# The near bias of four heads moved from GpSimd's multiplies to TensorE's sums, with a rewritten expert selection and shared MLP

### Which function is being tuned?

```python
q = (layernorm(x) @ Wq).reshape(B, S, H, D).transpose(0, 2, 1, 3)
k, v = ...                                    # from ctx @ Wkv
scores = einsum('bhsd,bhkd->bhsk', q, k) + rel_bias[buckets].transpose(2, 0, 1)[None]
out = einsum('bhsk,bhkd->bshd', softmax(scores), v).reshape(B, S, E)
x = x + out @ Wo
xf = layernorm(x)
scores = sigmoid(xf @ gate_weight.T)
sfc = scores + e_score_correction_bias
group_scores = sfc.reshape(T, 8, 4).max(-1)   # the 4 best of 8 groups stay
masked = where(smask, sfc, 0.0)
_, topk_idx = top_k(masked, 6)
tw = 2.5 * take_along(scores, topk_idx) / sum
routed = sum over the chosen experts of tw * down(silu(gate(xf)) * up(xf))
shared_out = (silu(xf @ shared_gate_w.T) * (xf @ shared_up_w.T)) @ shared_down_w.T
x = x + routed + shared_out
```

### What was edited?

- Pairs 1 and 7 of the eight pairs of heads (heads 2, 3, 14, 15) get their near bias from TensorE: the bias itself, not its exponential, is split into three bf16 parts, and three products with the identity add them to the scores in PSUM before the exponential. These pairs lie in the odd chunks of the first and the last eight of each batch. GpSimd multiplies for the other six pairs. The tables are built and stored in the projection stage, three bf16 tables of four heads beside one f32 table of twelve.
- The selection finds the best four groups with the max and match-replace instructions in place of pairwise comparisons; TensorE copies the selection mask to PSUM, and four short scans in place of one long one number the chosen experts. The steps of it are placed anew.
- The shared MLP of the tail works on the whole batch with hidden units on the partitions (512 columns a product), so the transposes of the hidden rows, their copies, and VectorE's copies of the result go; ScalarE copies the result.

```diff
+PE_PAIRS = (1, 7)
+POOL_PAIRS = tuple(i for i in range(H // 2) if i not in PE_PAIRS)
+HP, HB = 2 * len(POOL_PAIRS), 2 * len(PE_PAIRS)
...
+ON_POOL = [2 * (k // 8) + k % 2 in POOL_PAIRS for k in range(CH)]
...
+        def skew(name, at, src, width):
+            dst = bass.AP(tensor=sc[name].tensor, offset=at * P * (DIAG + P), ap=[[P * (DIAG + P), width], [DIAG + P + 1, P], [1, DIAG]])
+            sp.dma_start(dst, src.rearrange("h (o i) -> h o i", o=1).to_broadcast([width, P, DIAG])).then_inc(self.out, 16)
+
+        for at, h, width in runs(POOL_PAIRS):
+            skew("diag", at, self.ediag[h:h + width, :], width)
+        sp.wait_ge(self.dve, DIAG_SPLIT)
+        for p in range(3):
+            for at, h, width in runs(PE_PAIRS):
+                skew("diagb", p * HB + at, self.dparts[h:h + width, p, :], width)
...
+    def split_diagonals(self, v):
+        dve, dparts, drest = self.dve, self.dparts, self.drest
+        v.wait_ge(self.act, 1)
+        v.tensor_copy(dparts[:, 0, :], self.pd).then_inc(dve, 1)
+        v.wait_ge(dve, 5)
+        v.tensor_sub(drest[:, :], self.pd, dparts[:, 0, :]).then_inc(dve, 1)
+        v.wait_ge(dve, 6)
+        v.tensor_copy(dparts[:, 1, :], drest[:, :]).then_inc(dve, 1)
+        v.wait_ge(dve, 7)
+        v.tensor_sub(drest[:, :], drest[:, :], dparts[:, 1, :]).then_inc(dve, 1)
+        v.wait_ge(dve, 8)
+        v.tensor_copy(dparts[:, 2, :], drest[:, :]).then_inc(dve, 1)
...
-            sp.wait_ge(tables.out, 80)
+            sp.wait_ge(tables.out, 16 * (len(runs(POOL_PAIRS)) + 3 * len(runs(PE_PAIRS)) + 4))
             sp.dma_start(near[:, :, :], sc["diag"][:, :, P - 1:P - 1 + NEAR_W].rearrange("h k j -> k h j")).then_inc(c["near_in"], 16)
+            for p in range(3):
+                sp.dma_start(nearb[:, p, :, :], sc["diagb"][p, :, :, P - 1:P - 1 + NEAR_W].rearrange("h k j -> k h j")).then_inc(c["near_in"], 16)
...
-RT_CHOOSE_ON = {k: 2 for k in (1, 2, 3, 4, 6, 7, 8, 9)}
+RT_CHOOSE_ON = {1: 2, 2: 1, 3: 1, 4: 2, 6: 1, 7: 1, 8: 2, 9: 1}
...
-TAIL_CHOOSE_ON, TAIL_CHOOSE, TAIL_CHOOSE_STEPS, TAIL_COUNT_LAST = {0: 6, 1: 4, 2: 3, 3: 3}, range(14, 19), 4, 19
+TAIL_CHOOSE_ON, TAIL_CHOOSE, TAIL_CHOOSE_STEPS, TAIL_COUNT_LAST = {0: 4, 1: 3, 2: 2, 3: 2}, range(14, 18), 4, 18
...
-        up = [b[:, :].rearrange("p (c i) -> p c i", c=2) for b in st_[0:2]]
-        back, down = st_[2][:, 0:SI].rearrange("p (c q) -> p c q", q=P), [b[:, 0:E] for b in sp_[0:2]]
+        m_sel = flat_m[:, 2 * P:3 * P]
+        up, down = [(st_[0], st_[1]), (st_[2], sp_[0])], [b[:, :].rearrange("p (t e) -> p t e", e=E) for b in sp_[1:3]]
...
+        pieces = [("up", 0, 0), ("up", 0, 1)]
+        for n in range(1, B):
+            pieces += [("up", n, 0), ("down", n - 1, 0), ("up", n, 1), ("down", n - 1, 1)]
+        pieces += [("down", B - 1, 0), ("down", B - 1, 1)]
...
-                step(lambda: v.tensor_scalar(sig[:, :, :], ex[:, :, :], 1.0, None, ALU.add))
-                yield
-                step(lambda: v.reciprocal(sig[:, :, :], sig[:, :, :]))
+                step(lambda: v.reciprocal(sig[:, :, :], ex[:, :, :]))
                 yield
                 step(lambda: v.tensor_tensor(sfc[:, :, :], sig[:, :, :], each(ebias[:, :]), ALU.add))
                 yield
                 step(lambda: v.tensor_reduce(gmax[:, :, :], groups(sfc[:, :, :]), X, ALU.max))
                 yield
-
-                gi = last1(gmax[:, :, :]).to_broadcast([P, TB, NG, NG])
-                gj = gmax[:, :, :].rearrange("p t (o g) -> p t o g", o=1).to_broadcast([P, TB, NG, NG])
-                step(lambda: v.tensor_tensor(gcmp[:, :, :, :], gj, gi, ALU.is_gt),
-                     lambda: v.tensor_tensor(geq[:, :, :, :], gj, gi, ALU.is_equal))
+                step(*[lambda t=t: v.max(gtop[:, t, :], gmax[:, t, :]) for t in range(TB)])
                 yield
-                step(lambda: v.tensor_tensor(geq[:, :, :, :], geq[:, :, :, :],
-                                             earlier[:, :, :].rearrange("p (o i) j -> p o i j", o=1).to_broadcast([P, TB, NG, NG]), ALU.mult))
+                step(lambda: v.memset(gtop[:, :, TOPG:8], SENT))
                 yield
-                step(lambda: v.tensor_tensor(gcmp[:, :, :, :], gcmp[:, :, :, :], geq[:, :, :, :], ALU.add))
+                step(*[lambda t=t: v.match_replace(gleft[:, t, :], gtop[:, t, :], gmax[:, t, :], 2 * SENT) for t in range(TB)])
                 yield
-                step(lambda: v.tensor_reduce(rank[:, :, :], gcmp[:, :, :, :], X, ALU.add))
-                yield
-                step(lambda: v.tensor_scalar(rank[:, :, :], rank[:, :, :], float(TOPG), None, ALU.is_lt))
-                yield
-                step(lambda: v.tensor_tensor(cand[:, :, 0:NE].rearrange("p t (g s) -> p t g s", s=GS), groups(sfc[:, :, :]),
-                                             last1(rank[:, :, :]).to_broadcast([P, TB, NG, GS]), ALU.mult))
+                step(lambda: v.scalar_tensor_tensor(cand[:, :, 0:NE].rearrange("p t (g s) -> p t g s", s=GS),
+                                                    last1(gleft[:, :, :]).to_broadcast([P, TB, NG, GS]), 1.5 * SENT,
+                                                    groups(sfc[:, :, :]), ALU.is_lt, ALU.mult))
...
-                step(lambda: v.tensor_scalar(sel[:, :, :], left[:, :, 0:NE], 1.5 * SENT, None, ALU.is_lt))
+                step(lambda: v.tensor_scalar(selb[:, 0:TB, :], left[:, :, 0:NE], 1.5 * SENT, None, ALU.is_lt),
+                     lambda: v.scalar_tensor_tensor(wgt[:, :, 0:NE], left[:, :, 0:NE], 1.5 * SENT, sig[:, :, :], ALU.is_lt, ALU.mult))
                 yield
-                step(lambda: v.tensor_copy(selb[:, 0:TB, :], sel[:, :, :]),
-                     lambda: v.tensor_tensor(wgt[:, :, :], sel[:, :, :], sig[:, :, :], ALU.mult),
-                     lambda: v.tensor_tensor_scan(flat(nth[:, :, :]), flat(sel[:, :, :]), flat(nil[:, :, :]), 0.0, ALU.add, ALU.add))
-                yield
-                step(lambda: v.tensor_reduce(wsum[:, :], wgt[:, :, :], X, ALU.add),
-                     lambda: v.tensor_scalar(pairs[u][:, :, :, 1].bitcast(I32), nth[:, :, :], ybase[:, b:b + 1], None, ALU.add))
-                yield
-                step(lambda: v.tensor_scalar(wsum[:, :], wsum[:, :], 1e-20, None, ALU.add))
+                step(lambda: v.tensor_reduce(wsum[:, :], wgt[:, :, :], X, ALU.add))
                 yield
                 step(lambda: v.reciprocal(winv[:, :], wsum[:, :]))
                 yield
-                step(lambda: v.scalar_tensor_tensor(pairs[u][:, :, :, 0], wgt[:, :, :], SCALE,
+                step(lambda: v.scalar_tensor_tensor(pairs[u][:, :, :, 0], wgt[:, :, 0:NE], SCALE,
                                                     winv[:, :].rearrange("p (t o) -> p t o", o=1).to_broadcast([P, TB, NE]), ALU.mult, ALU.mult))
                 assert done[0] == R_CHOSEN, done
...
                 step(lambda: v.tensor_tensor(key[:, :, :], m_cnt[:, 0:TB, :], each(carry[:, :]), ALU.add))
+                step(*[lambda t=t: v.tensor_tensor_scan(rows_i[u][:, t, :], m_sel[:, t * NE:(t + 1) * NE], first_row[:, :],
+                                                        float(b * S * TOPK + t * TOPK), ALU.add, ALU.add) for t in range(TB)])
                 yield
                 step(lambda: v.tensor_tensor(carry[:, :], carry[:, :], m_cnt[:, TB, :], ALU.add),
-                     lambda: v.tensor_tensor(key[:, :, :], key[:, :, :], sel[:, :, :], ALU.mult))
-                assert done[0] == R_COUNTED + 1, done
+                     lambda: v.tensor_tensor(key[:, :, :], m_sel.rearrange("p (t e) -> p t e", e=NE), key[:, :, :], ALU.mult))
+                assert done[0] == R_COUNTED, done
                 yield
...
+            def gate_tanh(b, i):
+                s.wait_ge(r["up"].sem, r["up"].value(b, i + 1))
+                s.wait_ge(r["h"].sem, r["h"].value(b - 1, 2 * i + 2))
+                s.activation(sg[i], up[i][0][:, :], ACT.Tanh, scale=0.5).then_inc(r["silu"].sem, 1)
+
+            def shared_out(b, i):
+                s.wait_ge(r["dn"].sem, r["dn"].value(b, i + 1))
+                s.copy(acc[:, b, 2 * i:2 * i + 2, :], down[i]).then_inc(r["base"].sem, 1)
...
-                h_ = 4 * g + 2 * two
+                h_ = 2 * POOL_PAIRS.index(2 * g + two)
                 g_.wait_ge(c["ex"].sem, c["ex"].value(n, 2 * k + 2))
                 g_.tensor_tensor(pr[k % 4][:, :, lo:hi], pr[k % 4][:, :, lo:hi], near[:, h_:h_ + 2, at:at + hi - lo],
                                  ALU.mult).then_inc(c["mul"].sem, 1)
...
-                    t.matmul(st_[m % 3][:, :], ks[0:KS, n % 2, h_, kb * P:(kb + 1) * P], qs[0:KS, n % 2, h_, :],
-                             start=True, stop=True).then_inc(c["st"].sem, 1)
+                    last = t.matmul(st_[m % 3][:, :], ks[0:KS, n % 2, h_, kb * P:(kb + 1) * P], qs[0:KS, n % 2, h_, :],
+                                    start=True, stop=ON_POOL[k])
+                    if not ON_POOL[k]:
+                        lo, hi, at = near_range(kb)
```

(139 more changed lines are left out.)

64 lines of the change are left out of this document (27 added, 37 removed).

### Where does the old version spend its time?

The page is one execution under the profiler, slowest core; times in us unless marked ns, Lnnn a source line. Parts: engine busy times, 40 slices in busy tenths (PEclk is TensorE's granted clock), DMA queues, the critical chain, the costliest instruction groups (busy, mean ns, idle before and its releaser), DMA issues. The chain is left out here.

```text
span 1323.8 us, 23346 instructions
## 1 busy us (share of the span) xinstructions
PE 1120.8 (85%) x5411; PEld 637.5 (48%) x5412; DVE 872.6 (66%) x2094; ACT 585.5 (44%) x1499; POOL 722.2 (55%) x721
## 2 busy tenths in 40 slices
PE   4599466999888788787867898979999999999967
PEld 1355211333333333232323365658788887888723
DVE  4466376988989898989873446435555555555856
ACT  1245104667565657565656331234444444444400
POOL 0010003666588897989798855425555555555510
PEclk9889757999999999999998798979999999999978
DMA  6968994774837575765221493558555555555699
GB/s 147 178 240 275 225 107 81 90 112 42 117 78 169 87 153 103 133 124 116 87 88 61 168 415 99 203 170 286 171 165 164 167 171 168 168 165 165 217 373 371
DMA packets 121330, 219.08 MB, mean 165 GB/s; under 512 B 19673, under 2 KB 95024, under 8 KB 118084
## 3 DMA queue, kind: packets, MB, share of 16 engines
q1 hardware_dynamic: 97068, 157.39, 49.9%
q0 software_dynamic: 19968, 56.67, 12.1%
q10 hardware_dynamic: 4224, 4.19, 0.9%
HBM read 126.81 MB, written 95.56 MB: 168 GB/s over the span
## 5 line engine op out<-in xcount | busy, mean ns | idle before, releaser
L678 DVE TENSOR_REDUCE at_nm<-at_s 128x1 f32<-128x512 f32 x512 | 323.4, 680 | 74.1 <-PE at_s L1118 70.6
L1055 POOL TENSOR_TENSOR at_pr<-at_pr,weights 128x436 f32<-128x436 f32 (+1 forms) x256 | 286.9, 1122 | 129.3 <-ACT at_pr L947 124.5
L947 ACT ACTIVATE at_pr<-at_st 128x512 f32<-128x512 f32 x512 | 276.4, 597 | 177.7 <-PE at_st L1132 176.6
L1455 POOL DMA_INDIRECT y<-ex_y,ex_wi x224 | 220.3, 983 | 195.0 <-issue 111.5
L1118 PE MATMUL at_s<-weights 96*128 96x512 bf16 x512 | 206.8, 410 | 42.8 <-DVE at_nm L678 20.2
L1547 PE MATMUL ex_up<-weights,ex_xT 128*128 x896 | 236.0, 386 | 5.6 <-issue 5.6
L1070 POOL DMA_INDIRECT slots<-rt_rows,rt_slots x192 | 192.0, 1000 | 54.3 <-issue 39.5
L1132 PE MATMUL at_st<-weights 111*128 111x512 bf16 x512 | 197.7, 396 | 13.0 <-DVE rt_carry L934 11.0
L1547 PEld LDWEIGHTS ex_up<-weights,ex_xT 128*128 128x128 f32 x896 | 168.2, 191 | 41.5 <-issue 20.0
L1143 PE MATMUL at_o<-at_pr,at_vt 128*32 128x512 f32 x1024 | 143.2, 632 | 51.1 <-POOL at_pr L1055 51.1
L1476 ACT ACTIVATE ex_sg<-ex_up 128x128 f32<-128x128 f32 x224 | 62.1, 277 | 210.8 <-PE ex_up L1547 210.8
(11 more groups left out here) (162 smaller groups left out, 1297.3 us busy)
## 6 DMA issues: line engine op xcount, KB each, us to landing
ex_x<-slots SPq DMA_DIRECT2D x224, 160.0 KB, 2.3
weights<-parts SPq DMA_DIRECT2D x192, 128.0 KB, 7.5
weights<-y SPq DMA_DIRECT2D x16, 1536.0 KB, 12.8
parts<-pr_parts SPq DMA_DIRECT2D x8, 1536.0 KB, 5.7
weights<-in_experts SPq DMA_DIRECT2D x8, 1536.0 KB, 21.2
slots<-rt_padrow SPq DMA_DIRECT2D x33, 160.0 KB, 1.8
pr_x<-in_x SPq DMA_DIRECT2D x8, 512.0 KB, 7.9
pr_cT<-in_ctxT SPq DMA_DIRECT2D x8, 512.0 KB, 7.9
```

The source lines that it names most:

```text
L678: v.reduce_max(nm[:, j:j + 1], sp_[j % 3][:, :], X, negate=True).then_inc(c["mx"].sem, 1)
L947: s.activation(pr[k % 4][:, j, :], st_[m % 3][:, :], ACT.Exp).then_inc(c["ex"].sem, 1)
L1055: g_.tensor_tensor(pr[k % 4][:, :, lo:hi], pr[k % 4][:, :, lo:hi], near[:, h_:h_ + 2, at:at + hi - lo], ALU.mult).then_inc(c["mul"].sem, 1)
L1455: g.indirect_dma_start(sc["y"], bass.IndirectOffsetOnAxis(ap=wi[u][:, 1:2].bitcast(U32), axis=0), y[u % YR][:, :], None, bounds_check=NY - ...
```

### How long did it take before?

| | before |
|---|---|
| median of 3 runs | 1327.5 us (1324.55 to 1328.39) |
| the profiled execution | 1325.73 us, span 1323.8 us |
| PE busy | 1120.8 us (85%) |
| DVE busy | 872.6 us (66%) |
| POOL busy | 722.2 us (55%) |
| ACT busy | 585.5 us (44%) |

### Did it help?

The edit cost 1.5% of the run time.

The changed kernel takes 1347.22 us (median of 4 runs, 1346.29 to 1349.23) against 1327.49 us: a ratio of 1.0154 with a 95% interval of 1.0134 to 1.0174. It is slower by 19.7 us, and the spans of the two profiled executions, 1345.3 and 1323.8 us, differ by 21.5 us.

What follows compares the result with a forecast made beforehand. No engine alone bound a middle batch before; TensorE would after, at about 66 of 70 us. The terms -10 + 12 - 6 - 11 + 2 = -13 us led to a predicted 1313 us, range 1288 to 1334.

Steps and rivals of the forecast that it cites:

- The tables: Before attention: the bias tables in three more parts were to cost 2 us.
- The middle batches: Five middle attention batches: TensorE becomes the new bound at about 66 of 70 us; 2 us saved a batch, 10 us.
- The first two batches: First two attention batches: no scatters and TensorE busy 66.77 of 70 us, so most added products show; 12 us lost.
- The last batch: Last attention batch: no scores to compute ahead, GpSimd busy 27.24 of 30 us, so its relief shows; 6 us saved.
- The tail: Tail after attention: TensorE busy all 20 us from 780; shared MLP without 12.9 us of hidden-row transposes; 11 us saved.
- The strongest way to the other side: Attention: short products cost some 0.3 us, 14 us a batch; early batches lose 20 us; about 1345 us; slower given 0.22.
- The selection: Attention batches: VectorE's selection gets shorter; no size given and no term of its own in the sum.

### Why was the prediction wrong?

The forecast was 1313 us, faster by 14 (its own sum, 13 us, gives 1314.5); measured were 1347.2, slower by 19.7. Its direction fell by one term. Building and storing the bias tables in three more parts was put at 2 us before attention, with no row behind the figure; it cost 56.2 us. That is the main cause of the outcome: with the bias of all heads back on GpSimd the projection ended at 159.3 us, as before, in place of 215.6. Most of it is the partitions that the tables are stored from: with the same bytes in the same packets, stored from rows four partitions apart in stores of four rows, the kernel took 1304.2 us, 43 us less than the changed one, while bf16 stores of four rows from neighbouring partitions left it at 1350.6.

Point by point:

- **The tables: the step that failed.** The old kernel wrote its skewed table from 16 neighbouring rows in one DMA at 99 GB/s. The new one cuts the writes into runs of heads: two, ten, and six times two rows. Two or four bf16 rows of one group of four neighbouring partitions gave 24 to 25 GB/s, twelve f32 rows of three groups 74, sixteen of four groups 99; four rows from four different groups gave 80 in bf16 and 93 in f32. So the limit was which partitions the source lies in, not the bytes written (3,480 KB before, 435 + 2,175 + 6 x 217.5 = 3,915 KB after), nor the number of packets (a third of them ran at the same 24 GB/s), nor the number of DMA engines (share 0.13 with two rows, 0.21 with four, the rate alike). The Trainium skill's page SBUF — State Buffer, section "Door 1: The DMA port swizzle", says that partitions 0 to 3 share one port, measured there at 27.6 GB/s, and that 0 to 15 reach four, at 104; the traces agree, with 24 and 99, but for one stretch in which two f32 rows of one group, alone on the queue, moved 44 GB/s; there the measurement stands against the page, and no run explains it. The six stores kept the sync queue for 71.4 us, and the loads of `x` stand behind them in that queue; the pipeline of the projection waited 73.6 us for one load. With the six stores issued from GpSimd's queue instead, 16.9 of the 56.2 us came back, so both count: the slow source, and what stands behind it. The last 12.5 us, which stay with the rows four apart, aren't split further; the load of the third batch of `x` still goes out 15.3 us later there than in the kernel before.
- **The middle batches: mechanism right, size too small.** The forecast had TensorE as the new bound, busy 66 of 70 us, and 10 us won over the five middle batches. TensorE is busy 65.2 of 70 us, but the batch itself is shorter: those five won -0.2 to 6.3 us each, 21.5 together. The added products cost 0.168 us each and not 0.2 (8.1 us a batch in place of 9.6), and TensorE's wait for GpSimd's multiplies, 40.8 us in 280 with all heads on GpSimd, fell to 1.2 us.
- **The first two batches: right sign, half the size.** 12 us were forecast as lost; the two lengths between their residual loads grew by 4.0 and 2.0 us.
- **The last batch: right sign, nearly twice the size.** 6 us were forecast as won, 11.2 were.
- **The tail: right sign, too large.** 11 us were forecast from 12.9 us of transposes taken from TensorE. The shared MLP lost 21 us of TensorE time (110.5 to 89.4), but the tail up to the tile table lost 6.4 us, and 0.9 came behind it. After the tile table the sync queue issues the padding stores before the experts can load, and that stretch kept its length (tile table to the first expert load: 47.8 us before, 46.2 after), so TensorE being busy in all of a stretch didn't make it the bound of the stage. The shared MLP ran on beside those stores and ended before the first expert load in both kernels: TensorE was busy for 2.0 of the ten us from 860 before, with that load at 868.9 us, and for 2.6 of the ten from 869 after, with the load at 889.7.
- **The strongest way to the other side** was named as short products that cost as much as long ones, with 1345 us. The time is near, the cause another: the products cost less than forecast.
- **The selection** was said to shorten VectorE's work. It does (62.6 to 55.2 us of 70 with the selection and the shared MLP new and the bias all on GpSimd), and attention took 590.1 us against 590.7. Over 280 us TensorE's wait for VectorE fell from 11.2 to 1.6 us, and its wait for GpSimd rose from 29.1 to 40.8: with GpSimd still in the way, less work for VectorE, the busiest engine, won nothing. Whether the bias move would have won as much without the new selection no run shows.

Without the term of the tables the forecast was 15 us won (10 - 12 + 6 + 11); measured in the stages behind the projection were 27.3 + 6.4 + 0.9 = 34.6 us. The kernel that stores its tables from rows four partitions apart bears this out: its projection is still 12.5 us longer than before, and it is 21.4 us faster than the kernel before on the same chip.

### What carries over to other kernels?

A DMA out of few partitions can be held by the partitions it reads: here four bf16 rows gave 24 GB/s from one group of four neighbours and 80 from four groups. When a table of a few rows is written many times over, place the rows in different groups, or keep all the rows in one wide store. A slow store also costs what stands behind it in its issuing queue, so in a change that "only" adds set-up work, read the queue's timeline and not the bytes. The engine with the highest busy share need not be the bound: VectorE lost an eighth of its work in a middle stretch and won nothing while GpSimd held TensorE, and with that done, moving a quarter of GpSimd's multiplies to TensorE was worth 27 us of attention.

### What did the runs show of the hardware that was not expected?

- Twice the rows or a third of the packets left the rate of the bf16 stores at 24 GB/s; four rows four partitions apart in place of four neighbours raised it from 24 to 80 GB/s, at a share of the DMA engines of 0.28 in place of 0.21. Two f32 rows of one group, alone, moved 44 GB/s.
- Issuing can block: one store of 3,480 KB went out of the sync queue in 0.34 us in the old kernel, and six of 217.5 KB took 71.38 us in the new one. With these six on GpSimd's queue, they went out in 6.8 us, and three stores of 64 KB behind the f32 stores took 48.51 us to go out of the sync queue. What fills up there no run of this case shows.
- A product of 218 or 308 columns that follows others costs 0.168 us of TensorE's busy time on the mean, while its own record says 260 or 293 ns.
